# Selective scan: GpSimd takes every third product with C, from a state that the scan writes to SBUF

**Profile.** How to read it: one execution, slowest core, us unless ns; L and a number is a source line. 1 busy time by engine, 2 the same in 40 slices (tenths; PEclk the granted TensorE clock), 3 DMA queues, 4 the chain that set the end, 5 groups by cost and what they waited for, 6 DMA issues and landing times. The chain is left out here.

```text
span 3151.5 us, 32834 instructions
## 1 busy us (share of the span) xinstructions
PE 2361.9 (75%) x12512; PEld 803.9 (26%) x12512; DVE 1985.7 (63%) x2774; ACT 1977.1 (63%) x1894; POOL 976.1 (31%) x362
## 2 busy tenths in 40 slices
PE   4567777765455555556699988999759859999995
PEld 1122222333111111132222232222434412222223
DVE  5787888868699999978589926987440340121115
ACT  4779999812533322322299966998522239999991
POOL 5889999611066666602000310004000000000000
PEclk8889999978689999978899999999889969999998
DMA  2011111110054443301311010001010030111000
GB/s 70 1 41 41 57 65 41 41 50 8 7 174 146 147 146 134 107 9 28 69 30 26 11 39 1 11 11 41 11 38 0 10 84 14 29 27 29 14 6 26
DMA packets 67030, 144.67 MB, mean 46 GB/s; under 512 B 15607, under 2 KB 30031, under 8 KB 66160
## 3 DMA queue, kind: packets, MB, share of 16 engines
q1 hardware_dynamic: 66864, 142.46, 15.5%
HBM read 117.99 MB, written 24.25 MB: 45 GB/s over the span
## 5 line engine op out<-in xcount | busy, mean ns | idle before, releaser
L601 POOL TENSOR_TENSOR l0a_diff_pool<-l0a_A,l0a_a_of_t 128x2048 f32<-128x2048 f32 x128 | 532.4, 4211 | 34.7 <-ACT l0a_a_of_t L616 34.7
L1566 ACT ACTIVATE l2x_pT<-ps 128x1024 f32<-128x1024 f32 x512 | 495.7, 1021 | 7.3 <-PE ps L1525 5.3
L1566 ACT ACTIVATE l3he_pT<-ps 128x1024 f32<-128x1024 f32 x512 | 496.0, 1021 | 4.6 <-PE ps L1525 2.7
L1035 PE MATMUL ps<-l1s_hc,all_ident 128*128 128x512 f32 x512 | 262.0, 638 | 250.5 <-DVE l1s_hc L1063 228.9
L1015 POOL TENSOR_TENSOR l1s_dBx<-l1a_dtx,l1s_Bs 128x1024 f32<-128x1024 f32 x128 | 301.1, 2354 | 290.3 <-DVE ps L1051 157.0
L580 DVE SCALAR_TENSOR_TENSOR l0a_diff_dve<-l0a_A,l0a_pos,ps 128x512 f32<-128x512 f32 x512 | 344.7, 740 | 44.2 <-PE ps L455 44.2
L1024 ACT ACTIVATE ps<-l1a_dt,l1a_A 128x1024 f32<-128x1024 f32 x128 | 143.0, 1118 | 320.8 <-DVE l1s_hc L1063 320.8
L1629 DVE COPY l3he_oT<-ps 128x512 f32<-128x512 f32 x16 | 11.1, 692 | 445.6 <-PE ps L1539 445.6
L1525 PE MATMUL ps<-l3h_Qs,l3h_Ks 75*128 75x512 bf16 x1024 | 268.3, 385 | 26.2 <-DVE ps L1614 26.2
L1525 PE MATMUL ps<-l2m_Qs,l2m_Ks 75*128 75x512 bf16 x1024 | 270.1, 388 | 9.8 <-PEq L1848 9.8
L633 ACT ACTIVATE l0a_diff_pool<-l0a_diff_pool 128x2048 f32<-128x2048 f32 x128 | 237.7, 1901 | 54.0 <-POOL l0a_diff_pool L601 53.9
(11 more groups left out here) (400 smaller groups left out, 3220.5 us busy)
## 6 DMA issues: line engine op xcount, KB each, us to landing
l1s_Bs<-l1a_bc SPq DMA_DIRECT2D x64, 512.0 KB, 3.6
l1s_Cs<-l1a_bc SPq DMA_DIRECT2D x64, 512.0 KB, 4.3
l0a_band_rows<-l0a_band SPq DMA_DIRECT2D x32, 512.0 KB, 5.3
l0a_band<-l0a_exps SPq DMA_DIRECT2D x16, 512.0 KB, 5.1
l2m_Ks<-l2m_parts SPq DMA_DIRECT2D x36, 128.0 KB
l2m_Qs<-l2m_parts SPq DMA_DIRECT2D x72, 64.0 KB
l3h_Ks<-l3h_parts SPq DMA_DIRECT2D x36, 128.0 KB
l3h_Qs<-l3h_parts SPq DMA_DIRECT2D x72, 64.0 KB
```

Source lines behind the costliest of these rows:

```text
L601: pool.tensor_tensor(out, window(s), atb[:, p % 2, :].unsqueeze(1).broadcast_to([P, 4, CH]), ALU.subtract).then_inc(diff_pool, 1)
L1035: mm = pe.matmul(g.ps[:, (4 + 2 * h + q) * CH:(5 + 2 * h + q) * CH], g.ident[:, :], hc[:, m % NHC, q * CH:(q + 1) * CH], start=(n == 0), s ...
L1566: act.activation(pT[:, turn % NPT, :], g.ps[:, slot * QC:(slot + 1) * QC], ACT.Exp).then_inc(expd, 1)
```

**Timings so far.**

| what | us |
|---|---|
| time, median of 3 runs (3165.96 to 3166.88) | 3166.05 |
| the profiled execution's own time | 3153.26 |
| its span in the profile | 3151.5 |
| first start of a recurrence (L1051), from the span's start | 875.8 |
| last start of a product with C (L1063) | 1339.5 |
| VectorE busy in products with C (L1063), 128 of them | 156.7 |
| GpSimd busy in dBx (L1015), 128 of them | 301.1 |
| GpSimd idle before those, until the recurrence had ended | 157.0 |
| TensorE idle before its matmuls with `hc` (L1035), until the product with C | 228.9 |

**Computes.**

```python
def _selective_scan(x, dt, Bm, Cm, A, D):
    dA = jnp.exp(dt[..., None] * A)
    dBx = (dt * x)[..., None] * Bm[:, :, None, :]

    def step(h, inputs):
        dA_t, dBx_t, C_t = inputs
        h = dA_t * h + dBx_t
        y = jnp.einsum('bdn,bn->bd', h, C_t)
        return (h, y)
    ...
    return jnp.swapaxes(ys, 0, 1) + x * D[None, None, :]
```

**Change tried.** Every third step (m = 2, 5, 8 and so on, 42 of the 128) the recurrence writes h not in place in PSUM but into a new SBUF tile `hs` with two buffers, and GpSimd, not VectorE, multiplies it by C into `hc`. GpSimd does that two steps late: after the dBx of step m + 2 comes the product with C of step m. The ring of dBx goes from three tiles to five. The single count `hcd` becomes two, `weighed` (VectorE) and `weighed_pool` (GpSimd); the exponential of step m waits for the recurrence of step m - 2 where that one writes to SBUF; the second half's wait for the state is on the count `saved` of the copies.

```diff
@@ -967,7 +967,8 @@
         NG = 4
         SPG = NS * HV
         M = NG * SPG
-        NBS, NCS, NDB, NHC = 3, 4, 3, 4
+        NBS, NCS, NDB, NHC = 3, 4, 5, 4
+        EVERY, LAG = 3, 2
         U = r.sb("U", [P, HV, T])
         with ExitStack() as ctx2:
             r2 = Room(nc, ctx2, "l1s")
@@ -976,9 +977,11 @@
             db = r2.sb("dBx", [P, NDB, TH])
             hc = r2.sb("hc", [P, NHC, TH])
             state = r2.sb("state", [P, 2, SPG])
+            hs = r2.sb("h_for_pool", [P, 2, TH])
             b_loaded = [r2.sem("b_loaded%d" % k) for k in range(NBS)]
             c_loaded = [r2.sem("c_loaded%d" % k) for k in range(NCS)]
-            dad, dbd, scd, hcd = r2.sem("dA_done"), r2.sem("dBx_done"), r2.sem("scan_done"), r2.sem("weighed")
+            dad, dbd, scd, saved = r2.sem("dA_done"), r2.sem("dBx_done"), r2.sem("scan_done"), r2.sem("state_saved")
+            weighed, weighed_pool = r2.sem("weighed"), r2.sem("weighed_by_pool")
             accd, y_read, s1 = r2.sem("accumulated"), r2.sem("y_read"), r2.sem("steps")
 
             def place(m):
@@ -989,6 +992,19 @@
 
             def hpair(m):
                 return g.ps[:, m % 2 * TH:(m % 2 + 1) * TH]
+
+            def on_pool(m):
+                return m % EVERY == EVERY - 1
+
+            def pool_turns(m):
+                return m // EVERY
+
+            def wait_weighed(eng, m):
+
+                if m - pool_turns(m):
+                    eng.wait_ge(weighed, m - pool_turns(m))
+                if pool_turns(m):
+                    eng.wait_ge(weighed_pool, pool_turns(m))
 
             with nc.Block() as block:
 
@@ -1001,12 +1017,12 @@
                             sp.wait_ge(dbd, HV * (k - NBS + 1))
                         sp.dma_start(Bs[:, k % NBS, :], bcd[i, n, at].unsqueeze(0).broadcast_to([P, TH])).then_inc(b_loaded[k % NBS], 16)
                         if k >= NCS:
-                            sp.wait_ge(hcd, HV * (k - NCS + 1))
+                            wait_weighed(sp, HV * (k - NCS + 1))
                         sp.dma_start(Cs[:, k % NCS, :], bcd[i, NS + n, at].unsqueeze(0).broadcast_to([P, TH])).then_inc(c_loaded[k % NCS], 16)
 
                 @block.gpsimd
                 def _(pool):
-                    for m in range(M):
+                    def spread(m):
                         gr, i, half, n, h = place(m)
                         k = m // HV
                         pool.wait_ge(b_loaded[k % NBS], 16 * (k // NBS + 1))
@@ -1015,12 +1031,27 @@
                         pool.tensor_tensor(db[:, m % NDB, :], dtx[:, i, h, half * TH:(half + 1) * TH], Bs[:, k % NBS, :],
                                            ALU.mult).then_inc(dbd, 1)
 
+                    def weigh(m):
+                        k = m // HV
+                        pool.wait_ge(c_loaded[k % NCS], 16 * (k // NCS + 1))
+                        pool.wait_ge(scd, m + 1)
+                        if m >= NHC:
+                            pool.wait_ge(accd, m - NHC + 1)
+                        pool.tensor_tensor(hc[:, m % NHC, :], hs[:, m // EVERY % 2, :], Cs[:, k % NCS, :], ALU.mult).then_inc(weighed_pool, 1)
+                    for m in range(M + LAG):
+                        if m < M:
+                            spread(m)
+                        if m >= LAG and on_pool(m - LAG):
+                            weigh(m - LAG)
+
                 @block.scalar
                 def _(act):
                     for m in range(M):
                         gr, i, half, n, h = place(m)
-                        if m >= 2:
-                            act.wait_ge(hcd, m - 1)
+                        if m >= 2 and on_pool(m - 2):
+                            act.wait_ge(scd, m - 1)
+                        elif m >= 2:
+                            act.wait_ge(weighed, m - 1 - pool_turns(m - 1))
                         act.activation(hpair(m), dt[:, i, h, half * TH:(half + 1) * TH], ACT.Exp,
                                        scale=Al[:, i, h, n:n + 1]).then_inc(dad, 1)
 
@@ -1028,7 +1059,10 @@
                 def _(pe):
                     for m in range(M):
                         gr, i, half, n, h = place(m)
-                        pe.wait_ge(hcd, m + 1)
+                        if on_pool(m):
+                            pe.wait_ge(weighed_pool, pool_turns(m + 1))
+                        else:
+                            pe.wait_ge(weighed, m + 1 - pool_turns(m + 1))
                         if n == 0 and gr:
                             pe.wait_ge(y_read, HV * (gr - 1) + h + 1)
                         for q in range(2):
@@ -1047,20 +1081,23 @@
                         dve.wait_ge(dad, m + 1)
                         dve.wait_ge(dbd, m + 1)
                         if gr % 2:
-                            dve.wait_ge(hcd, m - SPG + 1)
-                        dve.tensor_tensor_scan(hpair(m)[:, view], hpair(m)[:, view], db[:, m % NDB, view], first,
+                            dve.wait_ge(saved, gr // 2 * SPG + m % SPG + 1)
+                        if on_pool(m) and m >= 2 * EVERY:
+                            dve.wait_ge(weighed_pool, pool_turns(m) - 1)
+                        to = hs[:, m // EVERY % 2, :] if on_pool(m) else hpair(m)
+                        dve.tensor_tensor_scan(to[:, view], hpair(m)[:, view], db[:, m % NDB, view], first,
                                                ALU.mult, ALU.add).then_inc(scd, 1)
                         dve.wait_ge(scd, m + 1)
                         if gr % 2 == 0:
                             end = 0 if i else TH - 1
-                            dve.tensor_copy(state[:, i, n * HV + h:n * HV + h + 1], hpair(m)[:, end:end + 1])
+                            dve.tensor_copy(state[:, i, n * HV + h:n * HV + h + 1], to[:, end:end + 1]).then_inc(saved, 1)
 
                     def weigh(m):
                         k = m // HV
                         dve.wait_ge(c_loaded[k % NCS], 16 * (k // NCS + 1))
                         if m >= NHC:
                             dve.wait_ge(accd, m - NHC + 1)
-                        dve.tensor_tensor(hc[:, m % NHC, :], hpair(m), Cs[:, k % NCS, :], ALU.mult).then_inc(hcd, 1)
+                        dve.tensor_tensor(hc[:, m % NHC, :], hpair(m), Cs[:, k % NCS, :], ALU.mult).then_inc(weighed, 1)
 
                     def gather(gr):
                         _, i, half, _, _ = place(gr * SPG)
@@ -1078,7 +1115,8 @@
                                 dve.nop().then_inc(y_read, 1)
                     for m in range(M):
                         scan(m)
-                        weigh(m)
+                        if not on_pool(m):
+                            weigh(m)
                         if m % SPG == HV - 1 and m > SPG:
                             gather(m // SPG - 1)
                     gather(NG - 1)
```

**Forecast.** The prediction took VectorE and GpSimd as almost equal, either setting the scan stage's pace; 42 x 1.14 = 48 us off VectorE, less some 3 us, gave about 45 us saved, so 3121 us, range 3114 to 3138.

**Outcome.** Change in run time: -1.6%.

| | before | after |
|---|---|---|
| time, median (lowest to highest), us | 3166.01 (3161.06 to 3166.88) | 3112.07 (3105.74 to 3129.43) |
| ratio to before, with its 95% interval | | 0.9839 [0.9815, 0.9863] |
| the profiled execution's span, us | 3151.5 | 3103.7 |
| first start of a recurrence to last start of a product with C, us | 463.7 | 417.1 |
| the same, to the end of the last addition into U (L1077, L1114), us | 470.1 | 424.3 |

The kernel is 54 us faster by the medians, 43 to 59 us by the interval, that is a time of 3107 to 3123 us. In the two traces the scan stage is 45.8 us shorter (470.1 - 424.3) and the rest of the span differs by 2 us. The layers ahead of the stage take the same time: the first recurrence starts at 875.8 in both.

What follows compares the result with a forecast made beforehand.

Steps and rivals of the forecast that it cites:

- 48 us taken off VectorE: Scan stage: 42 products with C moved off VectorE, each worth 1.14 us from its start to the next recurrence.
- VectorE is never idle and sets the pace: Scan stage: VectorE goes one step every 3.53 us without idling; after the change three steps take about 9.44 us.
- GpSimd comes out almost equal, and either sets the pace: Scan stage: GpSimd's four operations per three steps want 9.24 or 9.44 us; pace 9.45 to 9.6 us with semaphore latency.
- The ring of five lets GpSimd run ahead, and the lag of two hides its product: GpSimd in the scan stage: five dBx tiles let it run ahead; two steps' lag lets the recurrence finish before its product.
- The recurrence takes as long into SBUF as into PSUM: VectorE's recurrence in the scan stage: assumed to take equally long into SBUF and PSUM; listed at 2.35 us.
- Some 3 us given back where the balance tips to GpSimd or a copy shows: Scan stage: some 3 us lost in steps where GpSimd sets the pace or the state's 0.16 us copy shows.
- The strongest way to end slower: contention slows GpSimd by up to 1.23: Scan stage: GpSimd's four operations take 11.4 us, 0.8 more than before per three steps; about 3200 us in all.
- the slower outcome: Whole kernel: ending slower than before, given a chance of 0.05; GpSimd contention was named the strongest way there.

**Why the prediction was right.**

The forecast was 3121 us from a sum of 48 us taken off VectorE and some 3 us given back; measured were 3112.1 us, and 45.8 us from the first recurrence to the last addition into U. The median lies 2 us below the lower end of the forecast's range, 3114 us, and the interval of the measurement, 3107 to 3123 us, reaches into it. **The main cause is that VectorE, which never waits in the scan stage, has 42 of its 128 products with C taken off it, each worth the 1.14 us from its start to the next recurrence.** Step by step, each step of the forecast in short and then what the runs showed:

- VectorE is never idle and sets the pace: right. Three steps took 10.59 us before and 9.43 to 9.49 us after, with no wait on VectorE in the steady steps either time. The sum from the rows had been 9.44. With every fourth product moved in place of every third the kernel took 3132.9 us, and twelve steady steps took 38.9 us against 37.7, and 42.3 before: 1.14 us for each product moved.
- GpSimd comes out almost equal, and either sets the pace: VectorE does, by a hair. GpSimd's four operations fill 9.27 of 9.48 us, and the other 0.21 it waits for the recurrence. With its product cut to 8 columns the pace stayed at 9.43 us; with 64 products on it, it became the bound, at 6.91 us for two steps, and the kernel was only 14 us faster than before. Every third is the best of the three shares tried.
- The ring of five lets GpSimd run ahead, and the lag of two hides its product: the lag was needed, the ring was not. With three tiles of dBx the stretch from the first recurrence to the last product took the same 417.1 us. The recurrence did not quite end before its product was asked for: GpSimd was free at 1156.43 us and the recurrence ended at 1156.50, so GpSimd, not VectorE, waits. With a lag of one step VectorE waited 1.14 us in three steps for dBx and the time was that of before (ratio 1.0003).
- The recurrence takes as long into SBUF as into PSUM: 2.279 against 2.290 us. With the recurrences moved to SBUF but the products left on VectorE the kernel took 3168.7 us, ratio 1.0007.
- Some 3 us given back where the balance tips to GpSimd or a copy shows: the size was somewhat too large and the places were others. 42 x 1.14 = 47.9 us less the 45.8 measured is 2.1 us. Of that 0.9 us is one addition of xc * D that took 3.27 us instead of 2.39, held up by GpSimd; 0.8 us is the wait of the last additions into U for TensorE, which got GpSimd's last product late, and is absent with that product cut to 8 columns; 0.35 us is one product with C that started late, from a cause that stays open. Steps with a copy lost nothing: three took 10.63 us before and 9.49 after.
- The strongest way to end slower: contention slows GpSimd by up to 1.23: it didn't come about in the steady steps. GpSimd's dBx took 2.353 us both times, and with GpSimd's product cut to 8 columns VectorE's pace stayed the same. The contention was seen for VectorE operations that read two operands from SBUF; in the steady steps both the recurrence and the product read one from PSUM. This is a rule of the Trainium skill, GPSIMD Engine Reference, section Key points, which names VectorE instructions with two SBUF inputs among those that contend with GpSimd. The trace agrees: dBx took 3.41 us beside a product with both operands in SBUF and 2.35 beside one from PSUM. Knowing it, the chance of the slower outcome could have been set lower, and the 0.9 us looked for in the additions into U.

The medians fell 54 us, 8 more than the scan stage accounts for. The interval, 43 to 59 us, covers both, and no run shows a gain in the other layers. The rest of the program scattered by 15 us between the profiled executions of eight kernels that are alike there, so this remainder is left unassigned.

**What to carry to other kernels.**

Where one engine never waits, each operation taken off it is worth the distance from its start to the next start, here 1.14 us and not its 1.22, and it stays worth that until the engine that takes it on is full: count both per period, since one step further (every second product in place of every third) gave 40 us of the 54 back. On the engine that takes it on, place the moved operation behind the work that the bounding engine needs next. The same operations one slot earlier, ahead of a dBx that VectorE needed, lost all of the gain. Before loading GpSimd, look for VectorE operations that read two tensors from SBUF: one of 1.28 us took 3.27 here, and 11.19 with every second product on GpSimd, while those with one operand in PSUM kept their 2.29 and 1.22 us beside it.

**What the runs showed of the hardware.**

**In these traces a VectorE operation with two SBUF operands and a GpSimd operation excluded each other.** The one that had started first ran, and the other stood still until it was done. Addition of xc * D with GpSimd at rest: 1.28 us. Where it or a product from SBUF was held up, it ended 1.08 us after the end of a GpSimd operation, nine times in seven kernels: 3.27 us in the changed one, 11.19 us with every second product on GpSimd, and 2.39 us before, where GpSimd ended at 1229.65 and the addition at 1230.73. The other way round, GpSimd's dBx grew by 1.06 us (2.35 to 3.41).

Whether VectorE gets in between two of GpSimd's operations that follow without a rest came out both ways. With all products on VectorE and every third recurrence in SBUF, a product from SBUF waited for one dBx, and the next dBx then stood still for it (rows of both engines' timelines, in order of time):

```profile
885.50 2.35 POOL L1034 TENSOR_TENSOR l1s_dBx<-l1a_dtx,l1s_Bs 128x1024 f32<-128x1024 f32 x1
885.89 3.04 DVE L1103 TENSOR_TENSOR l1s_hc<-l1s_h_for_pool,l1s_Cs 128x1024 f32<-128x1024 f32 x1
887.80 3.34 POOL L1034 TENSOR_TENSOR l1s_dBx<-l1a_dtx,l1s_Bs 128x1024 f32<-128x1024 f32 x1
```

The addition of 3.27 us with every fourth product on GpSimd did the same, and the dBx behind it took 3.33 us. With every second product on GpSimd the addition sat through five operations without getting in between any two of them (11.19 us). What decides between the two is open.

**TensorE's clock fell where its waits grew.** TensorE adds `hc` in the order of the steps, so it waits for GpSimd's late product. The stretches with the mean granted clock (the columns are length, then busy us and instructions of PE, PEld, DVE, ACT and POOL, then the clock, the DMA share and GB/s), for before, after, and the kernel with GpSimd's product cut to 8 columns:

```profile
990.00:1335.00 345.00, 193.10 (x379) 67.17 (x378) 340.53 (x229) 105.55 (x95) 219.37 (x94) 0.97 0.39 136
```

```profile
980.00:1290.00 310.00, 207.36 (x373) 79.99 (x374) 305.12 (x198) 105.12 (x94) 289.83 (x125) 0.87 0.45 151
```

```profile
980.00:1285.00 305.00, 191.12 (x376) 66.47 (x376) 300.47 (x196) 103.97 (x93) 218.80 (x124) 0.97 0.44 152
```

And the longest of TensorE's waits for a product in the same stretches, in the same order:

```profile
PE ps L1035 <- DVE l1s_hc L1063: 131.8, 87, 1.6
```

```profile
PE ps L1069 <- POOL l1s_hc L1040: 75.1, 30, 2.8
```

```profile
PE ps L1069 <- DVE l1s_hc L1100: 81.3, 56, 1.6
```

With waits of at most 1.6 us for a product the mean clock was 0.97 of 2.4 GHz. With waits of 2.8 us for GpSimd's product it was 0.87, so part of the stretch ran at 1.2 GHz, and over the whole stage the same matmuls took 707 ns in the mean instead of 638. In the steady steps it cost nothing, since no wait of VectorE there ends with TensorE. At the end VectorE waited 0.79 us for TensorE, behind GpSimd's late last product; how much of that is the clock was not measured.
